# Graph-quantile layer on one core: half-row gather columns for the later pairs of batches, finishing by pairs, the last pair turned by chunks, and a top fold from moved signs

## The chip, the cores and the metric

One NeuronCore of a Trainium2 chip runs the whole kernel in one launch. The metric is the device time of one execution in microseconds (us), the median of several runs. Engines by their profile names: PE (TensorE matmul, PEld its weight loads), DVE (VectorE), ACT (ScalarE), POOL (GpSimd), SP (SyncE, issues loads). A "q" behind a name (SPq, ACTq) is that engine's instruction queue issuing a DMA.

## The reference

There are 8 batches of 1024 nodes with 64 channels, and a 0/1 adjacency of 1024 x 1024 per batch (about 4 neighbours a node). For each batch:

```python
h   = maximum(layernorm(x), 0)
adj = dilate(adj)            # self loops; nodes of over 10 neighbours lose every skip-th one, both ways
agg = 0.25*q25 + 0.5*q50 + 0.25*q75   # interpolated quantiles of h over each node's neighbours, per channel
out = x + mask * (relu((h + agg) @ W1 + b1) @ W2 + b2)
```

## The kernel before

Rows of a batch are ordered by degree, so that 128-row tiles with the same cap on neighbours can be sorted by one network. The work is a fixed list of steps (STEPS): list 0, 1, 2, 3, sort 0, list 4, 5, sort 1, list 6, 7, sort 2, sort 3. A list step handles one batch, a sort step one pair of batches; in sort g the pair g-1 is finished in between, and the last pair behind everything. All engines follow this order, each in its own program, with semaphores between them.

**A list step** (one batch). ACT takes the sign of each adjacency tile (L951), PE folds four quarters of a row into one number of bits (fold_pair, L1155 to L1160), DVE takes the eight largest (top_entries). From degree counts DVE makes the one-hot matrix of the order (make_hot, L587), PE moves the row records by it (move_rows, L1194, and move_low, L1207). The tile with most neighbours, "top", needs 16 entries: DVE scales the one-hot four times (L645, top_hot) and PE folds the signs through it with 32 matmuls of 256 columns (fold_top, L1169). DVE then makes lists of neighbours (list_top, list_sorted, nidx at L735) and, inside list_rows, the layer-norm statistics of the next batch (L573 to L578); ACT finishes those (normalise, L962 to L971) after its remaining signs, between own_values and tents. ACT's order in a list step is: three signs, mid_part (L983), a sign, sorted_records, two signs, own_values, two signs, normalise, high_part, tents.

**A sort step** (one pair). POOL gathers neighbour rows from a table in DRAM with one indirect DMA per slot and 128-row tile (L533), by classes of tiles: CLASSES gives first tile, number of tiles, slots, spare wires. That is 43 gathers a batch, 344 in all. DVE runs min and max networks over each class (sort_class, L768 and L777), ACT multiplies each wanted rank of each tile by its weight (weigh, L1024), PE sums the ranks into a PSUM bank of eight tiles, "chunk" (sum_class, L1229), and the sum is split into three bf16 parts: ACT copies it (split_sums, L1040), PE subtracts the copy (L1236), twice over.

**Finishing a batch** (whole_batch on PE, half_out on ACT): per quarter of 256 nodes, 8 + 8 matmuls turn the parts back into node order and channel-major form (L1250, L1254), two add the node's own value (L1257), ACT copies two results (L1059, L1060), PE multiplies by W1 in two steps (L1269, L1270), ACT applies relu, PE multiplies by W2 (L1275, L1277), ACT masks (L1075), DVE adds x (finish, L791), ACT issues the store (L1083). DVE makes the one-hot for it beforehand (back_order). In sort g, batch 2g-2 is finished ahead of class 0's weighing, batch 2g-1 ahead of class 1's, on PE and ACT alike:

```python
for k in range(NK):          # PE; ACT does half_out, weigh, split_sums in the same places
    if k < len(back):
        whole_batch(back[k])
    ...
    sum_class(i, k)
```

## Time and profile before

| what | value |
|---|---|
| median of 3 runs | 586.02 us (584.05 to 586.12) |
| the profiled execution, its own time | 588.19 us |
| its span in the trace | 586.5 us |
| granted TensorE clock, mean of the span | 0.787 of full speed |
| busy: PE, DVE, ACT, POOL | 427.7, 449.2, 278.0, 377.1 us |

The span is the time between the first and the last instruction of the trace; the profiled time has 1.7 us around it. No engine is busy all the time, so what counts is which one is waited for in each stage. L numbers are lines of the kernel before.

### The profile page before, as it was taken

What the parts mean: (1) busy time and instruction counts of PE and PEld (TensorE: products, weight loads), DVE (VectorE), ACT (ScalarE), POOL (GpSimd) and SP (SyncE); (2) the same over time, 40 slices, a digit from 0 to 9 for tenths busy, and PEclk for the clock granted to TensorE, in tenths of its full rate; (3) what the DMA queues carried; (4) which work ended last, traced back from release to release, by engine and by line L of the source; (5) the groups of instructions that cost most, each with busy time, mean ns of one, the idle gap of its engine ahead of it and who ended that gap; (6) DMA issues with size and microseconds to landing.
All of it is one profiled execution on the core that took longest, in us unless ns stands there. A gap on an engine that the chain in (4) does not pass through costs nothing.

```text
span 586.5 us, 10949 instructions
## 1 busy us (share of the span) xinstructions
PE 427.7 (73%) x3523; PEld 303.9 (52%) x3523; DVE 449.2 (77%) x1803; ACT 278.0 (47%) x842; POOL 377.1 (64%) x389
## 2 busy tenths in 40 slices
PE   3486969680064877839898767839798699987995
PEld 1273737370052554627675446536576467755674
DVE  3689998999999399999996189799999978842100
ACT  5566373734065725452527635212536826376332
POOL 5005777777777777777777787777777777740000
PEclk9997867686565877768777879687787787976978
DMA  8975975786114466672122361321412151112002
GB/s 276 272 285 147 142 240 170 193 144 208 25 22 25 23 170 203 185 196 55 25 24 22 27 203 27 60 53 33 23 26 25 21 99 24 25 20 53 20 0 40
DMA packets 56962, 56.20 MB, mean 96 GB/s; under 512 B 41284, under 2 KB 43204, under 8 KB 56900
## 3 DMA queue, kind: packets, MB, share of 16 engines
q1 hardware_dynamic: 12612, 35.77, 17.9%
q0 software_dynamic: 11008, 11.29, 17.0%
q10 hardware_dynamic: 33280, 8.39, 6.6%
q8 instruction: 30, 0.49, 0.3%
q14 instruction: 32, 0.26, 0.2%
HBM read 49.13 MB, written 6.29 MB: 95 GB/s over the span
## 4 chain that ended last, share of the span: by engine, by line
DVE 44%; PE 39%; ACT 8%; issue 4%; DMA 3%; SPq 2%; ACTq 0%; DVEq 0%
PE ps L1229 9%; DVE arena L768 8%; DVE arena L777 7%; PE ps L1250 5%; ACT arena L1024 5%; PE ps L1254 5%; DVE onehot L587 5%; PE ps L1169 4%; DMA adj_ring<-in_adj 3%; PE ps L1277 3%; PE ps L1269 3%; PE ps L1270 3%; PE ps L1257 2%; ACT parts L1040 2%; PE ps L1275 2%
## 5 line engine op out<-in xcount | busy, mean ns | idle before, releaser
L533 POOL DMA_INDIRECT arena<-table,nidx x344 | 369.2, 1073 | 144.4 <-issue 104.5
L1229 PE MATMUL ps<-arena,ident 128*128 128x128 f32 (+1 forms) x280 | 80.1, 460 | 59.0 <-ACT arena L1024 58.9
L768 DVE TENSOR_TENSOR arena<-arena 128x128 f32<-128x128 f32 (+1 forms) x416 | 110.4, 310 | 15.3 <-DMA arena<-table,nidx 9.7
L777 DVE TENSOR_TENSOR arena<-arena 128x128 f32<-128x128 f32 (+1 forms) x392 | 103.5, 306 | 1.2
L1229 PEld LDWEIGHTS ps<-arena,ident 128*128 128x128 f32 x280 | 60.6, 282 | 77.5 <-issue 44.5
L1024 ACT ACTIVATE arena<-arena,wgt 128x64 f32<-128x64 f32 x352 | 85.3, 336 | 30.7 <-DVE arena L777 30.7
L951 ACT ACTIVATE signs<-adj_ring,below 128x1024 f16<-128x1024 f32 x64 | 73.1, 1149 | 12.1 <-DMA adj_ring<-in_adj 11.4
L1250 PE MATMUL ps<-onehot,parts 128*128 128x256 f16 x256 | 42.0, 319 | 13.8 <-issue 9.9
L1157 PE MATMUL ps<-signs,eyes 128*128 128x256 f16 x256 | 50.9, 336 | 0.0
L1059 ACT ACTIVATE o_sb<-ps 128x256 f32<-128x256 f32 x32 | 12.3, 383 | 79.7 <-PE ps L1257 79.7
L587 DVE TENSOR_SCALAR onehot<-descend,srec 128x1024 f16<-128x1024 f16 x64 | 26.2, 479 | 29.4 <-PE ps L1257 29.4
L1169 PE MATMUL ps<-signs,top_hot 128*128 128x256 f16 x256 | 45.0, 358 | 0.0
L1254 PE MATMUL ps<-onehot,parts 128*64 128x256 f16 x256 | 40.3, 310 | 0.0
L1250 PEld LDWEIGHTS ps<-onehot,parts 128*128 128x128 bf16 x256 | 27.2, 114 | 23.4 <-issue 17.8
L1169 PEld LDWEIGHTS ps<-signs,top_hot 128*128 128x128 f16 x256 | 32.0, 128 | 12.6 <-issue 1.8
L1254 PEld LDWEIGHTS ps<-onehot,parts 128*64 128x64 bf16 x256 | 29.0, 124 | 10.3 <-issue 8.5
L1207 PE MATMUL ps<-h_low,onehot 128*128 128x64 bf16 x1024 | 31.7, 194 | 2.7 <-ACT srec L987 2.7
L966 ACT ACTIVATE xh<-xh,shift,scale 128x64 f32<-128x64 f32 x64 | 22.1, 427 | 24.0 <-DVE shift L584 24.0
L1207 PEld LDWEIGHTS ps<-h_low,onehot 128*128 128x128 f16 x1024 | 30.7, 99 | 3.7 <-ACT srec L987 3.7
L623 DVE MAX8 ent<-ps 128x8 f32<-128x256 f32 x32 | 13.4, 420 | 23.3 <-PE ps L1157 23.3
L987 ACT ACTIVATE srec<-ps 128x88 f32<-128x88 f32 x8 | 1.9, 243 | 61.3 <-PE ps L1194 61.3
L1157 PEld LDWEIGHTS ps<-signs,eyes 128*128 128x128 f16 x256 | 23.2, 111 | 15.0 <-issue 6.3
(161 smaller groups left out, 621.3 us busy)
## 6 DMA issues: line engine op xcount, KB each, us to landing
adj_ring<-in_adj SPq DMA_DIRECT2D x64, 512.0 KB, 5.2
arena<-table,nidx POOLq DMA_INDIRECT x344, 2.8
table<-xh ACTq DMA_DIRECT2D x8, 256.0 KB, 2.7
h_rows<-xh ACTq DMA_DIRECT2D x8, 256.0 KB, 3.4
xr<-in_x ACTq DMA_DIRECT2D x8, 256.0 KB, 3.8
out<-yb ACTq DMA_DIRECT2D x8, 256.0 KB, 3.9
xh<-in_x SPq DMA_DIRECT2D x1, 256.0 KB, 3.0
table<-padrow SPq DMA_DIRECT2D x8, 0.2 KB
```

The costliest lines, as they stand in the source:

```text
L533: pool.indirect_dma_start(out=wires(g, k)[:, s, r * len(GROUPS[g]) + i, :], out_offset=None, in_=tables[b][:, :], in_offset=bass.IndirectO ...
L587: return note(nc.vector.tensor_scalar(onehot[:, t, :], descend[:, :], scalar, None, ALU.is_equal), hot_ready)
L768: mins.append(note(nc.vector.tensor_tensor(G[:, mn, :, :], G[:, sa, :, :], G[:, sb_, :, :], ALU.min)))
L777: last = note(nc.vector.tensor_tensor(G[:, mx, :, :], G[:, sa, :, :], G[:, sb_, :, :], ALU.max), sorted_ready if (depth, j) == ends else None)
L951: act.activation(signs[:, t % NSIGN, :], adj_ring[:, c % NRING, t % CH, :], ACT.Sign, bias=below[:, 0:1], accum_out=acc[:, t:t + 1]).then_ ...
L1024: last = act.activation(col, col, ACT.Copy, scale=wgt[:, b % NB, r0 + t, r:r + 1])
L1157: last = nc.tensor.matmul(fold_ps[:, u % 2, s, :], eyes[:, q, :], signs[:, t % NSIGN, q * NF:(q + 1) * NF], start=False, stop=q == FOLD - 1)
L1169: last = nc.tensor.matmul(fold_ps[:, u % 2, 0, :], top_hot[:, q, t, :], signs[:, (b * T + t) % NSIGN, q * NF:(q + 1) * NF], start=False, s ...
L1207: last = nc.tensor.matmul(moved_ps[:, r // 4, r % 4, R_H:RW], onehot[:, t, r * P:(r + 1) * P], h_low[:, s, t, part, :], start=False, stop= ...
L1229: last = nc.tensor.matmul(bank[:, fill:fill + n, :], ident[:, :], G[:, where[r], :, :], start=first and r == 0, stop=False, skip_group_che ...
L1250: nc.tensor.matmul(bank[:, 0:NF], parts[:, where[r], 0:2 * C], onehot[:, r, cols], start=r == 0, stop=r == T - 1)
L1254: nc.tensor.matmul(low, parts[:, where[r], 2 * C:3 * C], onehot[:, r, cols], start=r == 0, stop=False, skip_group_check=True)
```

## The change

- **Classes.** Pair 0 is gathered as before. For pairs 1 to 3 a gather column holds 64 rows of either batch, at the same place of the degree order, so there are 16 columns a pair with finer caps (HALVED): 77 gathers a pair for 86. Both batches' lists must be there before the first gather. Lists, counts, own values are written in two halves of 64 partitions. The sort has 8 classes for 6 (248 min and max instructions a pair for 202, over 404 tile-columns for 470), the weighing 79 ACT instructions for 88.
- **Chunks.** A pair's 16 columns are summed in chunks of 7, 8 and 1 columns instead of 8 and 8. Each copy of a split is two instructions, one for each half of the partitions, each subtraction two matmuls; the other half of each part stays zero (cleared by POOL at the start, by DVE once in sort 1).
- **Finishing** is by halves of a pair: 16 columns x 3 parts = 48 matmuls of 512 node columns (both batches' channels on 128 output partitions), 4 for own values, one ACT copy, one W1 matmul of 512 columns per batch, 8 for W2. DVE makes 16 one-hots of 512 columns for a half.
- **The last pair** is turned by chunks inside sort 3 (turn_ahead), the rest of both halves goes together at the end.
- **The top fold**: PE moves the top tile's signs by the one-hot (move_top, 2 x 8 matmuls of 512 columns), ACT copies them to fp16 (top_signs, ahead of mid_part), PE folds them with 4 matmuls. The four DVE scalings go.
- **Statistics**: DVE keeps the mean; ACT squares (8 instructions a batch, with accumulation) and takes the root.
- x loads come as 8 DMAs for 2, b2 as 4 for 2, each reload of x and each store as 2 for 1.

```diff
-    CLASSES = [(0, 1, 14, 3), (1, 1, 7, 2), (2, 2, 5, 2), (5, 2, 3, 2), (4, 1, 4, 2), (7, 1, 2, 1)]
-    NK = len(CLASSES)
-    GROUPS = [[0, 1], [2, 3], [4, 5], [6, 7]]
+    WHOLE = [(0, 2, 14, 3), (2, 2, 7, 2), (4, 4, 5, 2), (10, 4, 3, 2), (8, 2, 4, 2), (14, 2, 2, 1)]
+    HALVED = [(0, 1, 14, 3), (1, 2, 8, 2), (3, 1, 6, 2), (4, 3, 5, 2), (7, 3, 4, 2), (10, 3, 3, 2), (13, 2, 2, 1),
+              (15, 1, 1, 1)]
+    COLS = 2 * T
+    HP = P // 2
+    GROUPS = [(2 * g, 2 * g + 1) for g in range(B // 2)]
+    NG = len(GROUPS)
+    halved = [g > 0 for g in range(NG)]
+    classes = [HALVED if halved[g] else WHOLE for g in range(NG)]
...
+    def pieces(g, i):
+        if not halved[g]:
+            return [(slice(0, P), slice(0, P), i)]
+        there = slice(i * HP, (i + 1) * HP)
+        return [(there, slice(0, HP), 0), (there, slice(HP, P), 1)]
...
+        for k, (c0, n, _, _) in enumerate(classes[g]):
+            ends = k + 1 == len(classes[g]) or fill + n + classes[g][k + 1][1] > T
+            chunks[g, k] = (n_chunk, fill, fill == 0, ends)
+            turns_at[g, k] = at
+            fill, at = fill + n, at + n
+            if ends:
...
-        parts = sb("parts", [P, GC, 3 * C], BF16)
+        xc = sb("xc", [P, T, C], BF16)
+        parts = sb("parts", [P, COLS, 3, 2, C], BF16)
...
+                if halved[g]:
+                    for b in bs:
+                        lists_in(b)
+                    for k, (c0, n, _, _) in enumerate(classes[g]):
+                        if places[g, k][1]:
+                            pool.wait_ge(summed, places[g, k][1])
+                        gather(g, k, range(c0, c0 + n), tables[bs[0]])
+                    continue
...
-                step(nc.vector.tensor_tensor(xc[:, :, :], xb, over(less_mean[:, cut], [P, T, C]), ALU.add))
-                step(nc.vector.tensor_tensor(xc[:, :, :], xc[:, :, :], xc[:, :, :], ALU.mult))
-                step(nc.vector.tensor_reduce(var[:, cut], xc[:, :, :], axis=AX.X, op=ALU.add))
-                note(nc.vector.tensor_scalar(var[:, cut], var[:, cut], 1.0 / C, 1e-5, ALU.mult, ALU.add), var_ready)
+                note(nc.vector.tensor_scalar(less_mean[:, cut], less_mean[:, cut], -1.0 / C, None, ALU.mult), mean_ready)
...
-                dve.wait_ge(*hot)
-                for q in range(FOLD):
-                    note(nc.vector.tensor_scalar(top_hot[:, q, :, :], onehot[:, :, 0:P], float(512 << q), None,
-                                                 ALU.mult), top_hot_ready)
...
+                for there, here, odd in pieces(g, i):
+                    last = note(nc.vector.tensor_scalar(nidx[there, g % 2, :, odd, :], lists[here, :, :], -1.0,
+                                                        float(table_at[b] + N), ALU.mult, ALU.add),
+                                idx_ready if odd or not halved[g] else None)
...
+            def back_order(f):
+                g, half = f // 2, f % 2
+                keys = descend[:, half * N // 2:(half + 1) * N // 2]
+                if f == 2 * NG - 1:
+                    for c in range(COLS):
+                        make_hot(late_hot[:, c, :], keys, own_at[:, g, c // 2, c % 2:c % 2 + 1], late_ready)
+                    return
+                hot_user_done(dve, use_of["finish", f])
+                for c in range(COLS):
+                    make_hot(half_hot(f)[:, c, :], keys, own_at[:, g, c // 2, c % 2:c % 2 + 1], hot_ready)
...
+            def clear_parts():
+                dve.wait_ge(turned, 2)
+                note(nc.vector.memset(parts[HP:P, :, :, 0, :], 0.0))
+                note(nc.vector.memset(parts[0:HP, :, :, 1, :], 0.0), parts_clear)
...
+                    if i == NG - 1 and 3 <= k < 5:
+                        back_order(2 * i + k - 3)
...
+                for t in range(b * T, (b + 1) * T):
+                    act.activation(xc[:, t % T, :], rows_h(b)[:, t % T, :], ACT.Square, bias=less_mean[:, t:t + 1],
+                                   accum_out=var[:, t:t + 1]).then_inc(squared, 1)
...
+            def top_signs(b):
+                for half in range(2):
+                    act.wait_ge(top_moved, 2 * b + half + 1)
+                    act.activation(top_sign[:, half * 512:(half + 1) * 512], ps[:, half, :],
+                                   ACT.Copy).then_inc(top_in, 1)
...
+                for r in range(ranks_of(g, k)):
+                    for c in range(n):
+                        col = wire(g, k, where[r])[:, c, :]
+                        last = act.activation(col, col, ACT.Copy, scale=wgt[:, g % 2, c0 + c, r:r + 1])
...
+                n = fill + classes[g][k][1]
+                z = turns_at[g, k] + classes[g][k][1]
+                act.wait_ge(parts_clear, min(g, 1) + 1)
                 if g >= 1:
+                    act.wait_ge(turned, 2 * g)
                 bank = ps[:, 4 + c % 2, :].rearrange("p (t c) -> p t c", t=T)
+                act.wait_ge(summed, class_no[g, k] + 1)
                 for part in range(3):
                     if part:
                         act.wait_ge(part_less, 2 * c + part)
                     for i in range(2):
+                        if halved[g]:
+                            rows = slice(i * HP, (i + 1) * HP)
+                            last = act.activation(parts[rows, z - n:z, part, i, :], bank[rows, 0:n, :], ACT.Copy)
+                        else:
+                            last = act.activation(parts[:, z - n + i:z:2, part, i, :], bank[:, i:n:2, :], ACT.Copy)
+                    last.then_inc(part_out, 1)
...
+            def turned_half(f):
+                act.wait_ge(turned, f + 1)
+                act.activation(turned_sb(f), ps[:, 6 + f % 2, :], ACT.Copy).then_inc(turned_out, 1)
+            def hidden_half(f, i):
+                act.wait_ge(hidden, 2 * f + i + 1)
+                act.activation(hidden_sb(f, i), hidden_bank(f, i), ACT.Relu,
+                               bias=b1s[:, 0:1]).then_inc(hidden_out, 1)
+            def y_half(f):
+                g, half = f // 2, f % 2
+                if g >= 1:
+                    act.wait_ge(out_done[half], 32 * g)
+                act.wait_ge(y_ready, f + 1)
+                for i in range(2):
+                    for t in range(T // 2):
+                        at = (2 * g + i) * T + half * T // 2 + t
+                        last = act.activation(yb[:, half, i, t, :], y_bank(f)[:, i, t, :], ACT.Copy,
+                                              scale=mask[:, at:at + 1])
+                last.then_inc(y_out, 1)
...
+                    top_signs(i)
                     mid_part(i)
...
+            last = [2 * NG - 2, 2 * NG - 1]
+            for f in last:
+                reload_x(f)
+            for f in unstored:
+                store(f)
+            for f in last:
+                turned_half(f)
+            for i in range(2):
+                for f in last:
+                    hidden_half(f, i)
+            for f in last:
+                y_half(f)
+            for f in last:
+                store(f)
+            for half in range(2):
+                act.wait_ge(out_done[half], 32 * NG)
...
+            def move_top(b):
+                use = use_of["list", b]
+                for half in range(2):
+                    pe.wait_ge(fold_free, unit_no(b, PAIRS - 2 + half) + 1)
+                    for t in range(T):
+                        pe.wait_ge(hot_ready, hots_through[use] + t + 1)
+                        last = nc.tensor.matmul(ps[:, half, :], onehot[:, t, 0:P],
+                                                signs[:, (b * T + t) % NSIGN, half * 512:(half + 1) * 512],
+                                                start=t == 0, stop=t == T - 1)
+                    last.then_inc(top_moved, 1)
...
+                pe.wait_ge(top_in, 2 * (b + 1))
                 nc.tensor.matmul(fold_ps[:, u % 2, 0, :], ones_h[0:2, :], key_rows[:, :], start=True, stop=False)
+                for q in range(FOLD):
+                    last = nc.tensor.matmul(fold_ps[:, u % 2, 0, :], eyes[:, q, :], top_sign[:, q * NF:(q + 1) * NF],
+                                            start=False, stop=q == FOLD - 1)
...
+                    n += fill
                     for part in range(2):
                         pe.wait_ge(part_out, 3 * c + part + 1)
+                        for i in range(2):
+                            last = nc.tensor.matmul(bank[:, 0:n, :], minus[:, :], parts[:, z - n:z, part, i, :],
+                                                    start=False, stop=(part, i) == (1, 1), skip_group_check=True)
+                        last.then_inc(part_less, 1)
...
+            def turn_columns(f, a, z):
+                g, half = f // 2, f % 2
+                bank = ps[:, 6 + half, :]
+                for o in range(a, z):
+                    for part in range(3):
+                        nc.tensor.matmul(bank, parts[:, o, part, :, :], half_hot(f)[:, order[g][o], :],
+                                         start=o == 0 and part == 0, stop=False, skip_group_check=True)
+            def turn_own(f):
+                g, half = f // 2, f % 2
+                for t in range(T // 2):
+                    last = nc.tensor.matmul(ps[:, 6 + half, t * P:(t + 1) * P], xh[:, g, half * T // 2 + t, :, :],
+                                            ident[:, :], start=False, stop=t == T // 2 - 1, skip_group_check=True)
                 last.then_inc(turned, 1)
...
+            def hide(f, i):
+                pe.wait_ge(turned_out, f + 1)
+                nc.tensor.matmul(hidden_bank(f, i), w1s[:, i, :], turned_sb(f), start=True,
+                                 stop=True).then_inc(hidden, 1)
+            def y_rows(f):
+                y = y_bank(f)
+                for i in range(2):
+                    nc.tensor.matmul(y[:, i, :, :], ones_f[0:1, :], b2s[:, :, :], start=i == 0, stop=False,
+                                     skip_group_check=True)
+                for i in range(2):
+                    if i and f < 2 * NG - 2:
+                        pe.wait_ge(hidden_out, 2 * f + 2)
+                    for t in range(T // 2):
+                        last = nc.tensor.matmul(y[:, i, t, :], hidden_sb(f, i)[:, t * P:(t + 1) * P], w2s[:, :],
+                                                start=False, stop=(i, t) == (1, T // 2 - 1), skip_group_check=True)
+                last.then_inc(y_ready, 1)
+            def turn_ahead(k, a):
+                z = turns_at[NG - 1, k] + classes[NG - 1][k][1]
+                if a == 0:
+                    pe.wait_ge(hot_ready, hots_through[-1])
+                    pe.wait_ge(late_ready, COLS)
+                    pe.wait_ge(y_out, 2 * NG - 2)
+                pe.wait_ge(part_out, 3 * (chunks[NG - 1, k][0] + 1))
+                for f in (2 * NG - 2, 2 * NG - 1):
+                    turn_columns(f, a, z)
+                return z
...
+            def whole_half(f):
+                g = f // 2
+                pe.wait_ge(hot_ready, hots_through[use_of["finish", f] + 1])
                 pe.wait_ge(part_out, 3 * chunks_through[g])
-                half_batch(b, 0)
-                half_batch(b, 1)
+                if f >= 1:
+                    pe.wait_ge(y_out, f)
+                turn_columns(f, 0, COLS)
+                turn_own(f)
+                hide(f, 0)
+                hide(f, 1)
+                pe.wait_ge(hidden_out, 2 * f + 1)
+                y_rows(f)
...
+                    if i == NG - 1 and due and (k >= due[0] + 2 or k == len(classes[i]) - 1):
+                        turned_to = turn_ahead(due.pop(0), turned_to)
                     sum_class(i, k)
-            for b in GROUPS[-1]:
-                whole_batch(b)
+                    if i == NG - 1 and chunks[i, k][3]:
+                        due.append(k)
+            last = [2 * NG - 2, 2 * NG - 1]
+            turn_ahead(due.pop(0), turned_to)
+            for f in last:
+                turn_own(f)
+            pe.wait_ge(flag_ready, 1)
+            pe.wait_ge(self_in, B)
+            pe.wait_ge(fold_free, B * UNITS)
+            for i in range(2):
+                for f in last:
+                    hide(f, i)
+            for f in last:
+                pe.wait_ge(hidden_out, 4 * NG)
+                y_rows(f)
```

## Rows read from the trace of the kernel before

**Rows 1.** The page's chain that ended last, shares of the span by engine
```profile
DVE 44%; PE 39%; ACT 8%; issue 4%; DMA 3%; SPq 2%; ACTq 0%; DVEq 0%
```
**Rows 2.** Gathers: POOL group (count, busy, mean, idle before), waits, last one (start, length)
```profile
L533 POOL DMA_INDIRECT arena<-table,nidx x344 | 369.2, 1073 | 144.4 <-issue 104.5 <-DVE nidx L735 39.9
...
DVE arena L768 <- DMA arena<-table,nidx: 9.7, 3, 6.5
...
521.37 1.07 POOL L533 DMA_INDIRECT arena<-table,nidx  x1 [0.31 <-issue]
```
**Rows 3.** Timeline of DVE in list step 3: start us, length us, what, count
```profile
116.41 1.50 DVE L645 TENSOR_SCALAR top_hot<-onehot 128x1024 f16<-128x1024 f16 x4
...
120.11 0.67 DVE L655 TENSOR_TENSOR h_low<-res,h_low 128x512 bf16<-128x512 f32 x1
...
121.66 0.69 DVE L575 TENSOR_TENSOR xc<-xh,less_mean 128x512 f32<-128x512 f32 x1
...
124.30 0.42 DVE L665 MAX8 top_ent<-ps 128x8 f32<-128x256 f32 x1
```
**Rows 4.** Timeline of ACT in list step 3 (in brackets: idle before, releaser)
```profile
108.09 2.76 ACT L966 ACTIVATE xh<-xh,shift,scale 128x64 f32<-128x64 f32 x8 [3.07 <-DVE shift L584]
...
117.14 0.62 ACT L983 ACTIVATE h_low<-res 128x512 bf16<-128x512 f32 x1
```
**Rows 5.** Timeline of PE: top fold of list 2, last fold and top fold of list 3
```profile
88.61 6.59 PE L1169 MATMUL ps<-signs,top_hot 128*128 128x256 f16 x32
...
114.63 1.03 PE L1157 MATMUL ps<-signs,eyes 128*128 128x256 f16 x4
...
118.36 5.39 PE L1169 MATMUL ps<-signs,top_hot 128*128 128x256 f16 x32
```
**Rows 6.** Timeline of PE: starts of finishing batches 2, 3, 4, and batch 5
```profile
396.25 1.87 PE L1250 MATMUL ps<-onehot,parts 128*128 128x256 f16 x8 [3.01 <-DVE onehot L587]
...
426.73 1.04 PE L1250 MATMUL ps<-onehot,parts 128*128 128x256 f16 x8
...
470.51 1.86 PE L1250 MATMUL ps<-onehot,parts 128*128 128x256 f16 x8 [0.89 <-ACT parts L1040]
...
497.48 1.04 PE L1250 MATMUL ps<-onehot,parts 128*128 128x256 f16 x8
498.45 1.06 PE L1254 MATMUL ps<-onehot,parts 128*64 128x256 f16 x8
...
502.28 0.70 PE L1269 MATMUL ps<-o_sb,w1s 128*128 128x256 f32 x2
...
505.21 0.66 PE L1277 MATMUL ps<-w2s,h_sb 128*128 128x64 f32 x4
```
**Rows 7.** Timeline of ACT, end of sort 3: weighing, a split, weighing
```profile
516.53 8.21 ACT L1024 ACTIVATE arena<-arena,wgt 128x64 f32<-128x64 f32 x34
...
526.68 0.60 ACT L1040 ACTIVATE parts<-ps 128x512 bf16<-128x512 f32 x1 [0.48 <-PE ps L1236]
...
528.25 7.26 ACT L1024 ACTIVATE arena<-arena,wgt 128x64 f32<-128x64 f32 x30
```
**Rows 8.** Groups: two ACT copies of 256 columns, over 128 and over 64 partitions
```profile
L1059 ACT ACTIVATE o_sb<-ps 128x256 f32<-128x256 f32 x32 | 12.3, 383 | 79.7 <-PE ps L1257 79.7
L1060 ACT ACTIVATE l_sb<-ps 64x256 f32<-64x256 f32 x32 | 11.7, 365 | 0.0
```
**Rows 9.** DVE: sort groups by shape, and one-hots of a finish (timeline)
```profile
L768 DVE TENSOR_TENSOR arena<-arena 128x128 f32<-128x128 f32 x348 | 84.1, 289 | 12.6 <-DMA arena<-table,nidx 8.0
...
L768 DVE TENSOR_TENSOR arena<-arena 128x256 f32<-128x256 f32 x68 | 26.4, 421 | 2.8 <-DMA arena<-table,nidx 1.7
...
527.96 3.24 DVE L587 TENSOR_SCALAR onehot<-descend,srec 128x1024 f16<-128x1024 f16 x8
```
**Rows 10.** The tail: ACT's queue issuing two stores, DVE's last add
```profile
539.36 1.75 ACTq L1083 DMA_DIRECT2D out<-yb  x2
...
581.14 0.69 DVE L791 TENSOR_TENSOR yb<-yb,xr 128x512 f32<-128x512 f32 x1 [20.97 <-ACT yb L1075]
```

579 lines of the change are left out of this document (257 added, 322 removed).

## The prediction

> **What bounds the kernel now.** First the chain of work that ended last [rows 1]: DVE has 44% of it, PE 39%, ACT 8%, POOL none. Yet the gathers look like the bound: 344 of them take 369.2 us busy and 104.5 us of issue gaps, 1.377 us apiece, so the queue runs without a pause from 48.7 us (522.4 less 473.7) to the last one at 521.37 [rows 2]. Who waited for them decides it: DVE's waits on gathers are 9.7 us in all [rows 2], and in the last sort ACT's weighing from 516.53 to 524.74 follows the finish of batch 5 on PE, with the next split right behind [rows 6, 7]. So the gathers run beside the path, with little to spare at the very end.
>
> The path has two kinds of stages. In the list steps DVE is busy nearly throughout. In the sorts PE and ACT take turns, each idle while the other works: PE finishes a batch, ACT weighs class 0, PE finishes the second batch, ACT weighs the rest and splits the sums with PE. Sort 2 lasts from 396.25 to 470.51, its parts being 30.5 us to the second finish at 426.73 and 43.8 us from there [rows 6]. Sort 3 and the tail take 116.0 us, from 470.51 to the end of the span at 586.5.
>
> **The change, part by part.** *Gathers.* Three pairs save 9 gathers each, 27 x 1.377 = 37 us of POOL. Since the lists arrive by DVE's order and not by POOL's, I book nothing: group 1 would end near 274 us, group 2 near 380, then POOL waits for list 7, and the last rows come near 500, long before the last sort needs them. The gain is only that DVE's small waits vanish. The longer constant work on POOL lies ahead of its first wait of 39.9 us [rows 2].
>
> *List steps.* DVE loses 1.4 us of one-hot scaling and 2.2 us of statistics (three instructions like the one at 121.66, 0.69 each, and a small one) [rows 3]. But a wait takes their place. With the scaling gone DVE is ready for h_low (L655) 2.2 us after 116.41, at 118.6. That instruction needs ACT's mid_part, which now stands in ACT's queue behind the two copies of the moved top signs. The move can start at about 115.8, when the last fold ends (114.63 + 1.03 [rows 5]); it streams 8192 columns, as the old fold did in 5.39 and 6.59 us [rows 5]. Bounds: 16 matmuls at 0.228 (below) are 3.6 us, at the low clock 6.8. I take 4.6, below 5.39 because the pause before the top fold goes: end at 120.4. One 512-column copy of 0.60 as in [rows 7] and latency: 121.1; mid_part 0.62 [rows 4]: 121.7; h_low, the remaining statistics and weights: 123.5, where list_top began at 124.30 [rows 3]. The fold of the moved signs ends before that. Index lists in two halves cost 0.2. ACT's eight squares, priced like the eight relus of 2.76 [rows 4] with 0.1 apiece for accumulation, take 3.5 us where ACT had 3.07 us of slack [rows 4]; the tents, now for pairs, give the rest back. Net -0.6 a list, -4.2 for seven; ends -1.6 and +1.6 a list. In list 0 the squares lie in the open (+3.5) and the gain covers part: +1.5, ends 0 and 3.5. Six more small loads and six x loads on SP lie ahead of adjacency loads; that is within these ends.
>
> *Sort 0.* Same classes; each copy becomes two of half the columns and each subtraction two matmuls, 0.6 a split: +1.2.
>
> *A finish.* At the high level a matmul of 256 columns starts every 0.121 us (497.48 to 498.45, eight) [rows 6]. For 512 columns the ends are 0.213 (the columns at 2.4 GHz) and 2 x 0.121; I take 0.228. So 48 are 10.9 us. A half turns 24,576 columns where a batch turned 16,384. Own values: 8 f32 instructions at 0.16 (W2's are 0.15 to 0.17 [rows 6]), 1.3. The copy of 0.60, formerly beside the next quarter's matmuls, is open: 0.85. W1: one step for two, 2 x 1.1 (256 columns took 0.63 [rows 6]; ends 0.9 and 1.3). Bias and W2 3.6, masking on ACT 2.1, formerly half of it beside PE. Sum 21.0 at the high level, where batch 5 took 19.05 (497.48 to 516.53 [rows 6, 7]). So half the W1 work and half the own values are given back by half as many columns again.
>
> *Sorts 1 and 2.* First half: the 16 one-hots cost 4.0 us (eight of double width took 3.24 [rows 9]; ends 3.2 and 6.5), +0.8; the finish starts cold, the first eight matmuls taking 1.87 for 1.04 [rows 6], for which I add 2.2; class 0 is weighed by 12 instructions for 24, 2.9 us at 0.241 (8.21/34 [rows 7]), with 0.6 for PE. Sum 27.5 for 30.5. The old stretch also waited for DVE's sort of class 0: 109 instructions at 0.242 (84.1/348); 64-wide ones cost some 0.07 less, by the slope from 84.1/348 to 26.4/68 for 128 columns more [rows 9], so that cover is gone and not missed. Second half: 21.0, then 67 weighings (16.1) and three splits. An old split took 3.5 us (524.74 to 528.25 [rows 7]), two of them 7.0. A copy over 64 partitions costs what one over 128 does, 365 against 383 ns [rows 8]. So each of three copies grows by 0.5, each of two subtractions by 0.21: 5.4 for 8 columns, 5.1 for 7, 2.9 for one, 13.4 in all. Sum 50.5 for 43.8. Net +3.7, twice: +7.4. DVE's sort keeps its length (46 instructions more, 14% fewer elements) and stays beside this, as does its clearing of the parts.
>
> *Sort 3 and tail*, from its first turn: first half and class 0 25.6, second finish 21.0, classes 1 to 3 8.4, split 5.1, class 4 2.9 with its sums 0.4 (63.4); 42 matmuls of chunk 0 9.6, half of it beside ACT's weighing; sums and split of chunk 1 7.2 (80.2); its 48 matmuls 10.9; last sum and split 2.7 (93.8). ACT then issues four reloads and four stores, 5.5 us by two for 1.75 [rows 10] and cheaper reloads, while PE turns one column and the own values in 4.0: 99.3. Copy 0.7, four W1 matmuls 4.4, relu 0.9, W2 of both halves 7.2, masking 2.1 (114.6); from the last add to the end 5.4 (581.14 to 586.5 [rows 10]) and 0.5 for the second store: 120.5 for 116.0, +4.5.
>
> **Sum.** +1.5 - 4.2 + 1.2 + 7.4 + 4.5 = +10.4 on the profiled 588.19, 598.6. That execution was 2.17 above the median of 586.02, so 596.4 against the median; I say 596.
>
> *The clock, weighed.* A row first: after a wait of 3.01 us the turning matmuls ran at 0.23 each, 1.2 GHz, and at 0.12, 2.4 GHz, in batch 5 [rows 6]; and the fold matmuls, nearly unbroken to 115.66, still ran at 0.26 [rows 5]. The Trainium skill (TensorE: Matmul & The Clock Gate, section "HAM oscillation — how this bites in real kernels") advises to run matmuls together instead of in short groups between waits, since every such wait costs a slow start. By that rule the unbroken blocks of this change would keep the high level, and the sum would be rival 2's; the fold row bears it out only in part.
>
> **Rivals.** 1, the forecast: 56%.
> 2, the other side: TensorE stays at 2.4 GHz from the fold through the move, and in the turns. Place: the seven later lists, where the move takes 3.6 us for 4.6 (-7.0), the cold starts of three finishes (-5.5), and 0.216 a turning matmul on the path (-4): 580. It decides where the move starts within a fraction of a us behind the fold and is at 0.23 a matmul. For it: no pause is left there. Against it: the fold row. 22%.
> 3, the gathers set the time after all: 586 - 37 = 549. Against it: 9.7 us of waits [rows 2]. 4%.
> 4, the move runs wholly at the low level, as nearly in list 2 (6.59 [rows 5]): +2.2 for seven lists, 612. 10%.
> 5, the split halves are not paid for (copies over half the partitions cost half): three sorts at 4.2 less, 584. Against it [rows 8]. 8%.
>
> **Numbers.** About 0.5% (2.9 us) is what a measurement can tell from no change. Faster: rival 3, three quarters of rival 2, some of 5 and of 1: 0.25. Same: the rest of 2, half of 5, a tenth of 1: 0.14. Slower: 0.61. The range 579 to 609 takes in rivals 2 and 5 and the ends of the unknown prices; it leaves out rival 3, most of 4 and the low end of 2.
>
> **What would show it.** Right: DVE waits at L655's successor for ACT some 3 us a list; the list step is within 1 us of its length; POOL waits once, for list 7; each split has six copies and takes 5 us; from sort 3's first turn to the end 118 to 123 us. Wrong: moving matmuls at 0.22 from their start (rival 2), a sort that waits for gathers (rival 3), or lists longer by 2 us (rival 4).

## The result and the profile after

The changed kernel takes 611.69 us (median of 4 executions, 611.02 to 613.55) where the kernel before takes 585.03 in the same comparison: ratio 1.046, 95% interval 1.0426 to 1.0495. It is slower, as forecast, but by 26.7 us (25.4 between the two profiled executions) where 10.4 were forecast, and beyond the range of 579 to 609. The profiled execution took 613.55 with a span of 611.8; L numbers from here on are lines of the kernel named. The medians of the runs e1 to e12 below are over all executions; without the one slow execution each of e4 (611.69), e5 (1230.61) and e6 (1904.60) they are 603.95, 578.54 and 593.78, and the ratios leave these three out.

Where the time came from is seen by cutting both timelines at the same places: the first turning matmul of each sort on PE, and list 6's first counting matmul of line L1183 before, L1303 after.

| stage, us | before | forecast | after |
|---|---|---|---|
| lists 0 to 5 and sort 0, to sort 1's first turn | 260.33 | +0.5 | 263.88 (+3.6) |
| sort 1, to list 6's count | 76.85 | +2.9 | 81.72 (+4.9) |
| lists 6 and 7, to sort 2's first turn | 59.07 | -0.4 | 59.64 (+0.6) |
| sort 2 | 74.26 | +2.9 | 79.55 (+5.3) |
| sort 3 and tail, to the end of the span | 115.99 | +4.5 | 127.01 (+11.0) |

(The forecast of 0.8 us for longer one-hots stands in the lists here, because DVE makes them ahead of the first turn.) The chain of the page hardly differs from [rows 1]:

```profile
DVE 42%; PE 39%; ACT 9%; issue 5%; DMA 2%; ACTq 1%; SPq 1%; DVEq 0%
```

POOL's group of gathers and PE's group of moving matmuls on the page, and a wait of POOL and one of DVE from the view of waits (who waits for whom: us in all, times, longest), against [rows 2]:

```profile
L600 POOL DMA_INDIRECT arena<-table,nidx x317 | 329.3, 1039 | 158.5 <-issue 96.0
...
L1280 PE MATMUL ps<-signs,onehot 128*128 128x512 f16 x128 | 41.0, 492 | 4.2 <-DVE ent L697 4.2
```

```profile
POOL arena L600 <- DVE nidx L806: 62.5, 2, 36.6
...
DVE h_low L724 <- ACT h_low L1082: 26.2, 8, 3.9
```

27 gathers fewer and 40 us less of them, and POOL waits once after its start, 25.9 us, for list 7. None of it reaches the end. DVE's new wait for h_low is 3.3 us a list. In list 3 (timelines of PE and DVE, against [rows 3, 5]) the 16 moving matmuls take 5.60 us, 0.35 each (over all eight lists 41.0 us for 128, 0.32 each), and the top list begins 0.85 us later than before, as much as the list's count is late (0.87):

```profile
116.97 5.60 PE L1280 MATMUL ps<-signs,onehot 128*128 128x512 f16 x16 [0.43 <-DVE ent L697]
...
123.75 0.69 DVE L724 TENSOR_TENSOR h_low<-res,h_low 128x512 bf16<-128x512 f32 x1 [3.77 <-ACT h_low L1082]
...
125.15 0.43 DVE L734 MAX8 top_ent<-ps 128x8 f32<-128x256 f32 x1
```

Sort 2, second half, is where the new form of a split shows (timeline of ACT; in brackets the idle time before and who ended it), against [rows 7]:

```profile
452.18 8.48 ACT L1125 ACTIVATE arena<-arena,wgt 128x64 f32<-128x64 f32 x35
462.37 1.09 ACT L1146 ACTIVATE parts<-ps 64x448 bf16<-64x448 f32 x2 [1.71 <-PE ps L1346]
464.10 1.09 ACT L1146 ACTIVATE parts<-ps 64x448 bf16<-64x448 f32 x2 [0.65 <-PE ps L1355]
465.83 1.09 ACT L1146 ACTIVATE parts<-ps 64x448 bf16<-64x448 f32 x2 [0.65 <-PE ps L1355]
...
474.87 1.19 ACT L1146 ACTIVATE parts<-ps 64x512 bf16<-64x512 f32 x2 [0.66 <-PE ps L1346]
477.19 1.20 ACT L1146 ACTIVATE parts<-ps 64x512 bf16<-64x512 f32 x2 [1.13 <-PE ps L1355]
479.51 1.20 ACT L1146 ACTIVATE parts<-ps 64x512 bf16<-64x512 f32 x2 [1.12 <-PE ps L1355]
...
482.43 0.45 ACT L1146 ACTIVATE parts<-ps 64x64 bf16<-64x64 f32 x2 [1.11 <-PE ps L1346]
```

The three splits take 4.55, 5.84 and 2.07 us, from the first copy to the next work of ACT. And the tail, from the chain in order of time (start, us, what), against [rows 10]:

```profile
567.27 12.63 PE ps L1365 x48
...
582.17 0.17 ACTq L1155
...
586.67 0.56 ACTq L1188
587.28 0.61 ACT o_sb L1159
588.02 4.53 PE ps L1377 x6
...
599.21 2.00 PE ps L1383 x4
601.21 3.62 PE ps L1389 x16
```

ACT's eight DMA issues hold the copy of the turned halves until 587.28, and PE waits for that copy ahead of its W1 step (timeline of PE):

```profile
588.02 1.45 PE L1377 MATMUL ps<-o_sb,w1s 128*128 128x512 f32 x2 [2.30 <-ACT o_sb L1159]
```

The W2 step of 16 matmuls (L1389) then takes 3.6 us, where the halves in the sorts took 2.00.

### The profile page after: what moved, and what is told of

The parts are those of the page before. It is cut to its first block, busy times and chain, and to the rows that moved or that the text cites. A ratio compares the mean times of both kernels' runs of the same rounds, so it can differ in the third digit from the quotient of the medians.

```text
span 611.8 us, 10097 instructions
## 1 busy us (share of the span) xinstructions
PE 428.8 (70%) x3183; PEld 262.8 (43%) x3183; DVE 439.9 (72%) x1944; ACT 293.9 (48%) x893; POOL 342.6 (56%) x379
## 4 chain that ended last, share of the span: by engine, by line
DVE 42%; PE 39%; ACT 9%; issue 5%; DMA 2%; ACTq 1%; SPq 1%; DVEq 0%
PE ps L1365 12%; PE ps L1346 9%; DVE arena L848 8%; PE ps L1280 7%; DVE onehot L661 6%; DVE arena L857 6%; ACT parts L1146 3%; PE ps L1389 2%; PE ps L1355 2%; PE ps L1377 2%; DMA adj_ring<-in_adj 2%; ACT arena L1125 2%; ACT yb L1174 1%; PE ps L1303 1%; PE ps L1383 1%
## 5 line engine op out<-in xcount | busy, mean ns | idle before, releaser
L600 POOL DMA_INDIRECT arena<-table,nidx x317 | 329.3, 1039 | 158.5 <-issue 96.0
L1346 PE MATMUL ps<-arena,ident 128*128 128x64 f32 (+3 forms) x306 | 78.8, 437 | 65.6 <-ACT arena L1125 64.9
L1365 PE MATMUL ps<-onehot,parts 128*128 128x512 f16 x336 | 88.9, 432 | 18.0 <-issue 11.4
L848 DVE TENSOR_TENSOR arena<-arena 128x64 f32<-128x64 f32 (+3 forms) x392 | 91.6, 270 | 5.8
L857 DVE TENSOR_TENSOR arena<-arena 128x64 f32<-128x64 f32 (+3 forms) x381 | 88.0, 266 | 1.0
L1125 ACT ACTIVATE arena<-arena,wgt 128x64 f32<-128x64 f32 x301 | 74.0, 350 | 27.4 <-DVE arena L857 27.3
L1045 ACT ACTIVATE signs<-adj_ring,below 128x1024 f16<-128x1024 f32 x64 | 72.8, 1140 | 9.9 <-DMA adj_ring<-in_adj 8.5
L1159 ACT ACTIVATE o_sb<-ps 128x512 f32<-128x512 f32 x7 | 4.2, 597 | 94.4 <-PE ps L1371 89.5
L1146 ACT ACTIVATE parts<-ps 64x448 bf16<-64x448 f32 (+2 forms) x54 | 24.2, 449 | 44.6 <-PE ps L1346 31.7
L1280 PE MATMUL ps<-signs,onehot 128*128 128x512 f16 x128 | 41.0, 492 | 4.2 <-DVE ent L697 4.2
L661 DVE TENSOR_SCALAR onehot<-descend,own_at 128x512 f16<-128x512 f16 x112 | 30.5, 348 | 17.8 <-PE ps L1371 17.8
L696 DVE MAX8 ent<-ps 128x8 f32<-128x256 f32 x32 | 13.4, 420 | 22.3 <-PE ps L1268 22.3
L1355 PE MATMUL ps<-parts,minus 128*128 128x512 bf16 (+2 forms) x44 | 13.8, 404 | 21.9 <-ACT parts L1146 18.8
L848 DVE TENSOR_TENSOR arena<-arena,selfv 128x128 f32<-128x128 f32 (+3 forms) x96 | 27.9, 292 | 1.2
```

The costliest lines, as they stand in the source:

```text
L600: pool.indirect_dma_start(out=wire(g, k, s)[:, c - classes[g][k][0], :], out_offset=None, in_=table[:, :], in_offset=bass.IndirectOffsetOn ...
L661: return note(nc.vector.tensor_scalar(to, keys, scalar, None, ALU.is_equal), made)
L848: mins.append(note(nc.vector.tensor_tensor(wire(g, k, mn), wire(g, k, sa), wire(g, k, sb_), ALU.min), sorted_ready if ends else None))
L857: last = note(nc.vector.tensor_tensor(wire(g, k, mx), wire(g, k, sa), wire(g, k, sb_), ALU.max), sorted_ready if final and j == tops[-1] e ...
L1045: act.activation(signs[:, t % NSIGN, :], adj_ring[:, c % NRING, t % CH, :], ACT.Sign, bias=below[:, 0:1], accum_out=acc[:, t:t + 1]).then_ ...
L1125: last = act.activation(col, col, ACT.Copy, scale=wgt[:, g % 2, c0 + c, r:r + 1])
```

## The experiments

Twelve kernels ran, each timed against the kernel before. Stages as in the table above, from each profile, in us:

| kernel | median | ratio to before, interval | to first turn | sort 1 | lists 6, 7 | sort 2 | sort 3, tail |
|---|---|---|---|---|---|---|---|
| after | 611.69 | 1.046, 1.0426 to 1.0495 | 263.9 | 81.7 | 59.6 | 79.6 | 127.0 |
| e1 | 607.61 | 1.0353, 1.0302 to 1.0404 | 260.5 | 81.7 | 59.6 | 79.6 | 122.5 |
| e2 | 599.48 | 1.0214, 1.0163 to 1.0265 | 258.6 | 74.8 | 58.6 | 73.6 | 132.0 |
| e3 | 610.54 | 1.0382, 1.0325 to 1.0438 | 264.3 | 81.8 | 59.9 | 79.5 | 123.9 |
| e4 | 606.48 | 1.0358, 1.028 to 1.0436 | 259.6 | 80.3 | 61.1 | 75.0 | 123.0 |
| e5 | 579.71 | 0.9884, 0.9804 to 0.9965 | 259.4 | 74.9 | 58.5 | 73.2 | 110.8 |
| e6 | 593.89 | 1.0108, 1.0071 to 1.0146 | 263.7 | 75.5 | 60.5 | 72.8 | 119.9 |
| e7 | 598.14 | 1.0167, 1.0086 to 1.0248 | 271.2 | 74.7 | 59.2 | 72.2 | 119.0 |
| e8 | 577.54 | 0.9856, 0.9794 to 0.9918 | 253.5 | 74.4 | 58.2 | 72.7 | 114.6 |
| e9 | 563.93 | 0.9611, 0.9583 to 0.9638 | 255.2 | 71.7 | 58.0 | 70.0 | 107.7 |
| e10 | 603.87 | 1.0293, 1.0257 to 1.033 | 258.5 | 80.8 | 59.3 | 78.4 | 126.7 |
| e11 | 605.69 | 1.034, 1.0308 to 1.0373 | 265.1 | 81.7 | 59.8 | 79.5 | 117.7 |
| e12 | 561.19 | 0.9602, 0.9579 to 0.9624 | 253.3 | 71.6 | 58.0 | 70.0 | 105.6 |

The column to the first turn scatters by 6.5 us between profiles whose code up to there is the same or nearly so (after, e1 to e6, e11); in after, e1, e3 and e11, whose sorts 1 and 2 are the same, those columns agree within 0.2. So what an edit does to a sort is read from its own column. (The expectation of e9 takes e8's first turn to be at 254.7 us; in the trace it is at 253.48.)

### The halved columns: e2, e5, e6

```diff
-    halved = [g > 0 for g in range(NG)]
+    halved = [False for g in range(NG)]
```

> The changed kernel with no halved columns: all four pairs are gathered as pair 0 is (WHOLE), 27 gathers more, chunks of 8 and 8, two splits for three. Theory: the halved columns cost what the third split and its lags cost in a sort (about 5 to 6 us less without them), but they also shorten DVE's sort of class 0 (15.7 us; whole it took 26 us), which then ends behind the first half's finish and gives some 6 us back a sort; the tail loses 2.7 us. So 604 to 614 us, likeliest 609. Rival: the splits alone made the sorts longer, and class 0's sort stays hidden: 5 us less for each of three sorts, 597 us. Second rival: the gathers count after all, and 37 us more of them show: over 618 us.

Sorts 1 and 2 fell by 6.9 and 6.0 us, near the first rival, but sort 3 and tail rose by 5.0. The likeliest case had the two sides even; in sort 1 the first half grew by 4.2 us only (12 weighings more, and 2.5 us of waiting for DVE's class 0) and the second fell by 11.1. The rise in sort 3 is one wait, for the gathers (DVE's wait of e2, and PE behind it):

```profile
DVE arena L848 <- DMA arena<-table,nidx: 27.6, 2, 27.0
```

```profile
506.22 5.66 PE L1346 MATMUL ps<-arena,ident 128*128 128x128 f32 x24 [21.98 <-ACT arena L1125]
```

The edit had taken pair 0's order of gathers along, batch by batch, so class 0 of batch 7 stood behind all of batch 6. e5 issues them class by class:

```diff
+                turns = [(k, i) for i in range(2) for k in range(len(classes[g]))]
+                if g:
+                    turns.sort()
+                for k, i in turns:
...
+                    gather(g, k, range(c0 + i, c0 + n, 2), tables[bs[i]])
```

> The kernel with whole columns of the second run, with the gathers of pairs 1 to 3 issued class by class for both batches in turn, as the kernel before issues them, and not batch by batch. Theory: in that run sort 3 waited 22 us for class 0 of batch 7, whose gathers stood behind all of batch 6; all else there was the change without halved columns, with sorts 1 and 2 of 74.8 and 73.6 us (81.7 and 79.6 with halved columns). Then sort 3 and tail fall from 132.0 to some 112 us and the time to 580 us, below the kernel before. Rival: the 27 gathers more are late in this order too, spread over the classes: 588 to 596 us.

579.71 us: the theory, and the rival is out. Sort 3 and tail are 110.8, DVE waits 2.3 us for gathers in all. The change without its halved columns is therefore faster than the kernel before, by 1.2% (interval 0.4 to 2.0%), with all 344 gathers in it. Its sort 2 has a first half of 30.5 us and a second of 42.7, the change 26.6 and 52.9. What costs 10.3 us in the second half, e6 tells in part. It lays the sums of both batches into one half of the parts, so that it no longer computes the layer and only prices the split:

```diff
                         if halved[g]:
-                            rows = slice(i * HP, (i + 1) * HP)
-                            last = act.activation(parts[rows, z - n:z, part, i, :], bank[rows, 0:n, :], ACT.Copy)
+                            if i == 0:
+                                last = act.activation(parts[:, z - n:z, part, 0, :], bank[:, 0:n, :], ACT.Copy)
...
-                        for i in range(2):
+                        halves = 1 if halved[g] else 2
+                        for i in range(halves):
```

> The changed kernel with halved columns, but each part of a split is one copy over 128 partitions and each subtraction one matmul over the first half of the parts; the sums of both batches of pairs 1 to 3 then lie in one half, so that their outputs mix. Theory: the split in halves is what a sort pays: its three splits took 4.55 + 5.84 + 2.07 = 12.5 us and should take 2.65 + 2.75 + 1.8 = 7.2, 5.3 less in each of three sorts: some 596 us. Rival: a copy over 64 partitions costs half one over 128, and the third chunk is the cost: within 2 us of 611.

593.89 us: the theory. Sort 2's splits in e6 (ACT):

```profile
456.13 0.54 ACT L1146 ACTIVATE parts<-ps 128x448 bf16<-128x448 f32 x1 [1.59 <-PE ps L1346]
457.12 0.54 ACT L1146 ACTIVATE parts<-ps 128x448 bf16<-128x448 f32 x1 [0.46 <-PE ps L1356]
458.12 0.54 ACT L1146 ACTIVATE parts<-ps 128x448 bf16<-128x448 f32 x1 [0.46 <-PE ps L1356]
...
466.48 0.60 ACT L1146 ACTIVATE parts<-ps 128x512 bf16<-128x512 f32 x1 [0.66 <-PE ps L1346]
```

One copy over 128 partitions takes 0.54 us where two over 64 take 1.09, and the wait for the subtraction is 0.46 for 0.65: by the same marks as above the three splits take 2.43, 2.65 and 1.3 us, 6.4 for 12.5. Sort 2 fell by 6.7, its first half stayed at 26.6. So of the 10.3 us the split in halves costs 6.7; the other 3.6 go with the third chunk and three weighings more, and no run parts them. Against this 3.9 are gained in the first half. The split in halves alone exceeds the growth of sorts 1 and 2 (4.9 and 5.3). In sort 3 and tail e6 is 7.1 us below the change and e5 16.2: e5 has no chunk of one column at the end, so ACT's eight DMA issues (542.58 to 547.01) lie beside the last 48 turning matmuls (from 543.28), and PE has no wait ahead of W1.

### The list steps: e7, e8, e10

e7 is the kernel before with the raw-sign fold alone (move_top, top_signs and the four matmuls come as in the change):

```diff
-                for q in range(FOLD):
-                    note(nc.vector.tensor_scalar(top_hot[:, q, :, :], onehot[:, :, 0:P], float(512 << q), None,
-                                                 ALU.mult), top_hot_ready)
...
+                    top_signs(i)
                     mid_part(i)
...
+                    move_top(i)
                     fold_top(i)
```

e8 moves one step besides:

```diff
+                if b + 1 < B:
+                    statistics(b + 1)
                 dve.wait_ge(mid_ready, b + 1)
                 dve.wait_ge(res_ready, b + 1)
                 note(nc.vector.tensor_tensor(h_low[:, s, :, 1, :], res[:, :, :], h_low[:, s, :, 0, :], ALU.subtract),
                      low_ready)
-                if b + 1 < B:
-                    statistics(b + 1)
```

> The kernel before with one part of the change: the top signs are moved raw and folded with four matmuls, the DVE scalings go; statistics, columns and finishing stay. Theory: DVE is ready for h_low 1.4 us sooner and waits for ACT's mid_part, which now stands behind the two copies of the moved signs, and the statistics of 2.2 us come after that wait; a list step is -0.2 to +0.6 us: 584 to 591 us. Rival: the move runs at the high clock level and takes 3.6 us: 1 us less for each of eight lists, 577 to 579 us.

> The same as the run before it with one step moved: DVE makes the statistics of the next batch ahead of its wait for h_low, not behind it. Theory: the wait of about 3 us is filled with these 2.2 us, the top list begins 1.2 to 1.7 us sooner in each list step: 573 to 577 us, faster than both kernels. Rival: the moved rows from PE, which begin only 0.5 us sooner, end last in the list step: 581 to 584 us.

e7 lost 11.5 us on the kernel before, more than either case: from list 2 to list 3 a list step took 31.3 us for 29.7. The move itself took 4.95 us in list 3. The list step of the expectation, -0.2 to +0.6 us, implies an open wait of 1.2 to 2.0 us behind the 1.4 saved, and 3.05 was measured (24.4 by 8). e8 won 9 us on before and 20.6 on e7. The waits of DVE in e7 and in e8:

```profile
DVE h_low L652 <- ACT h_low L980: 24.4, 8, 4.0
```

```profile
DVE h_low L654 <- ACT h_low L980: 4.9, 3, 4.1
```

The same instructions in another order: the raw-sign fold turns 1.5 us of DVE work [rows 3] into 3 us of DVE waiting, and is worth having only where something fills it. The change had the filling in hand and gave it to ACT. e10 gives it back, by e8's move and this:

```diff
+                step(nc.vector.tensor_tensor(xc[:, :, :], xb, over(less_mean[:, cut], [P, T, C]), ALU.add))
+                step(nc.vector.tensor_tensor(xc[:, :, :], xc[:, :, :], xc[:, :, :], ALU.mult))
+                step(nc.vector.tensor_reduce(var[:, cut], xc[:, :, :], axis=AX.X, op=ALU.add))
...
-                    act.activation(xc[:, t % T, :], rows_h(b)[:, t % T, :], ACT.Square, bias=less_mean[:, t:t + 1],
-                                   accum_out=var[:, t:t + 1]).then_inc(squared, 1)
```

> The changed kernel with one edit: the squares of the layer norm go back from ACT to DVE, ahead of DVE's wait for h_low. Theory: list 0 loses the squares that lay in the open there (2.8 us), and in each later list the wait of 3 to 4 us takes in the statistics, with what stands behind it now, 0.5 to 0.9 us less a list: 603 to 606 us. Rival: the statistics fill the wait exactly, the later lists keep their length, and only list 0 gains: 609 us.

603.87 us, the theory, and 7.8 below the change. The wait for h_low fell to

```profile
DVE h_low L730 <- ACT h_low L1081: 5.6, 5, 3.0
```

and list 0's count came at 21.36 us for 24.88: 3.5 us of the squares had lain open there.

### The order within a half: e4

```diff
+                    if k == 1 and back:
+                        weigh(i, 1)
+                        weigh(i, 2)
+                        half_out(back[1])
```

> The changed kernel with one edit in ACT's order: in sorts 1 to 3 the weighings of classes 1 and 2 (20 instructions) stand ahead of the second half's copies, in the 15 to 17 us in which ACT now waits for PE's turning. Theory: what made the sorts longer is that a half is one block, in which PE and ACT wait for each other in turn; 20 weighings at 0.242 leave the path, 4 to 5 us a sort: 598 us, between 596 and 602. Rival: the sums on PE or DVE's sort of class 3 end last in the second half anyway, at most 1 us a sort: 608 to 612 us.

606.48 us, between the two; the four executions spread from 600.69 to 611.69, and the profiled one is the fastest. The stages say why it falls short of the theory: sort 2 fell by 4.6 us and sort 3 with the tail by 4.0, as in the theory, sort 1 by 1.4. There DVE, which clears the parts in that sort (two instructions of 1.34 us each), had not sorted class 3 when ACT came to it (timeline of e4's ACT):

```profile
310.66 3.69 ACT L1125 ACTIVATE arena<-arena,wgt 128x64 f32<-128x64 f32 x15 [2.90 <-DVE arena L857]
```

So a half in one block leaves ACT idle on the path: after the change its copies waited 89.5 us in all for the turning, time in which weighing can be done (group of the page).

```profile
L1159 ACT ACTIVATE o_sb<-ps 128x512 f32<-128x512 f32 x7 | 4.2, 597 | 94.4 <-PE ps L1371 89.5
```

The copies of the kernel before waited 79.7 us [rows 8], so most of this wait is older than the change, and e4's gain does not show that the blocks made it.

### The tail: e1, e3, e11

e1 issues the reloads and stores ahead of the last class's split, e3 turns all 96 behind the last split, e11 is e1 with W1 and relu taken half by half:

```diff
+                    if i == NG - 1 and k == len(classes[i]) - 1:
+                        for f in (2 * NG - 2, 2 * NG - 1):
+                            reload_x(f)
+                        for f in back:
+                            store(f)
                     split_sums(i, k)
```

```diff
-                    if i == NG - 1 and due and (k >= due[0] + 2 or k == len(classes[i]) - 1):
-                        turned_to = turn_ahead(due.pop(0), turned_to)
...
-            turn_ahead(due.pop(0), turned_to)
+            turn_ahead(due.pop(), 0)
```

```diff
-            for i in range(2):
-                for f in last:
-                    hide(f, i)
-            for f in last:
-                pe.wait_ge(hidden_out, 4 * NG)
+            for f in last:
+                for i in range(2):
+                    hide(f, i)
+            for f in last:
+                pe.wait_ge(hidden_out, 2 * f + 2)
```

> The changed kernel (611.7 us) with one edit: the eight DMA issues of ACT in the tail (four reloads of x, four stores of the pair before) stand ahead of the last class's split, where ACT waits 12.6 us for PE, and no more ahead of the copy of the turned halves. Theory: these issues hold that copy, PE idles 2.3 us for it and then runs the W1 and W2 steps at the low clock level. Then the copy comes 1.4 us sooner and the stretch from the first W1 matmul to the last W2 matmul falls from 16.8 to about 11.5 us: some 606 us. Rival: TensorE would run at the low level there in any case (the turning before it is not all at the high one): only the 1.4 us, 610 us.

> The changed kernel without turn_ahead: the 96 turning matmuls of the last pair all stand behind its last split, unbroken. Theory: turning ahead hides nothing, for the sums of classes 4 to 7 wait on PE behind it; at 0.235 us each the 96 end about 1 us later than now, but ACT's eight DMA issues then lie beside them, PE has no wait of 2.3 us and keeps the high level in the W1 and W2 steps (5 us less): 606 to 609 us. Rival: half of the turning was hidden beside ACT's weighing, and showing it costs 8 to 10 us: 615 to 620 us.

> The first run's kernel (the eight DMA issues early, 607.6 us) with one more edit: in the tail PE and ACT take the W1 steps and relus half by half, so that PE no longer waits 1.08 us for the fourth relu ahead of W2. Theory: that pause is what drops the clock level in the W2 steps, which then take 2 x (1.1 + 2.0) us as in the halves before; 1.1 + 3.8 us less: 602 to 603 us. Rival: the W2 steps by themselves do not hold the high level and fall to the low one all the same: only the pause goes, 606 to 607 us.

e1's tail is 4.5 us shorter, where some 6 were expected. The wait and the slow W1 steps are gone, W2 is slow as it was (PE of e1):

```profile
582.19 1.10 PE L1378 MATMUL ps<-o_sb,w1s 128*128 128x512 f32 x2
...
588.00 3.14 PE L1390 MATMUL ps<-w2s,h_sb 128*128 128x64 f32 x16
...
593.07 3.68 PE L1390 MATMUL ps<-w2s,adj_ring 128*128 128x64 f32 x16
```

So the theory held for W1 and fell for W2. e3's stage is 3.1 us shorter than that of the change: turning ahead hides nothing, the rival of 8 to 10 us is out. Its median of 610.54 is above the theory's 606 to 609 all the same: W1 took 3.7 us and was fast, and of the W2 steps the second again took 3.68. e11's tail is 117.7, 4.8 less than e1's, with both W2 steps at 2.00 us; but its median is only 1.9 below e1's. The profile's list part happens to be the longest with this list code, and in the other executions the gain may be smaller. In the kernel with all edits (e12) the same order leaves no pause at all ahead of W2, and the second step is slow again:

```profile
544.13 2.00 PE L1396 MATMUL ps<-w2s,h_sb 128*128 128x64 f32 x16
546.06 1.67 PE L1390 MATMUL ps<-b2s,ones_f 1*128 1x256 f32 x4
547.65 3.67 PE L1396 MATMUL ps<-w2s,adj_ring 128*128 128x64 f32 x16
```

The fall of the level in W2 needs no pause; what the edit does is to begin W2 sooner. What sets the fall off stays open.

### All findings together: e9, e12

e9 is e5 with the statistics of e10 and class 1 weighed early; e12 adds the tail's order of e11. Of new lines there are only:

```diff
+                    if k == 1 and back:
+                        weigh(i, 1)
+                        half_out(back[1])
```

> The changed kernel with whole columns and gathers in turn (579.7 us), with the statistics back on DVE ahead of its wait for h_low, and with the weighing of class 1 ahead of the second half's copies on ACT. Theory: the three costs found are separate and their savings add. Stages by the runs before this: first turn at 254.7 us, sort 1 74.9, lists 6 and 7 58.3, sort 2 73.2, sort 3 and tail 110.8, less 14 weighings of 0.242 in each of three sorts, of which sort 1 shows less because DVE's sort is close behind: 8 us in all; span 564, time 566 to 568 us. Rival: with the stages shorter the gathers become the bound of sort 3, and the time stays at 572 to 576 us.

> The kernel of all findings (563.9 us) with the same edit of the tail's order. Theory: 1.1 + 3.3 us less, 559 to 560 us. Rival: the level falls all the same and only the pause goes: 562.5 to 563 us.

563.93 us (566 to 568 were expected) and 561.19 us: the savings add, and the changed kernel, mended, is 4% faster than the kernel before (0.9602, 0.9579 to 0.9624). e12 lies between its theory and its rival, as the rows above show: its sorts 1 and 2 are those of e9 within 0.1 us, and its sort 3 and tail are 2.1 shorter.

## Why the prediction was right in sign and wrong in size

**Right.** The gathers (37 us booked at nothing): 40 us less of POOL and no gain, and e5, with all of them again, is faster; they count only when put in the wrong order (e2). DVE's wait of some 3 us a list: 3.3. List steps within 1 us of their length, but for the first, which is 1.3 shorter: from count to count 27.75, 28.93, 28.70 after, 29.05, 29.04, 29.66 before. The first half of sorts 1 and 2, 26.7 from the first turn (27.5 less the 0.8 of one-hots): 26.3 and 26.6. A turning matmul at the high level, taken as 0.228: 0.219 (10.52 us for 48 in e5's sort 2). The second half to its weighing, 21.0: 20.3 (431.86 to 452.18). Six copies a split. Rivals 2 and 4 are out, since the move ran at 0.32 us a matmul on average, between the 0.22 of the one and the 0.43 (6.8 by 16) of the other; rival 3 by e5; rival 5 by e6. That rival 4 names 612, nearly the measured time, is luck: it puts 15 us into the seven later lists, and they are not where the time went.

**Sorts 1 and 2, +2.0 and +2.4 over the forecast.** The first step that failed is the 13.4 us of splits in "Sum 50.5 for 43.8". The forecast takes a split from the end of the weighing ahead of it to ACT's next work: 3.5 us before, and 5.1, 5.4 and 2.9 after. Between these marks the three splits of sort 2 took 6.3 us (from 460.66), 6.5 (from 474.21) and 3.2 (from 481.32), 16.0 in all; the 12.5 above leaves out ACT's waits for PE's last sums. The other terms came near: 20.3 for 21.0 to the weighing, and 16.3 for 16.1 of weighing. Two waits for PE make most of the 2.6 us. Ahead of the split of seven columns ACT waited 1.71 us, ahead of the old ones 0.85 and 0.64 (timeline of ACT before, sort 2):

```profile
456.96 0.60 ACT L1040 ACTIVATE parts<-ps 128x512 bf16<-128x512 f32 x1 [0.85 <-PE ps L1229]
...
467.50 0.60 ACT L1040 ACTIVATE parts<-ps 128x512 bf16<-128x512 f32 x1 [0.64 <-PE ps L1229]
```

In the split of eight columns ACT waited 1.13 and 1.12 us for the two subtractions, 0.48 before [rows 7], which is 0.65 more apiece where 0.21 was booked. The granted clock was 0.50 from 477 to 480 us. The finish ahead of the splits was not the mistake: that of batch 3, in the old stretch, took 21.2 us (426.73 to 447.89), longer than the 19.05 of batch 5 from which the prices come, and the new one is 0.8 shorter. So the growth of the second half, 9.15 us (52.93 for 43.78), is that of the splits, 16.0 for 6.9; the shorter finish and three weighings more cancel.

**The split in halves.** Copies by 0.5 apiece were booked, and they grew by 0.6 (1.19 for 0.60 at eight columns). But the forecast held the new splits against two old ones of 7.0 and did not ask what the same finish would cost without halved columns: e5's sorts are 6 to 7 us shorter.

**Sort 3 and tail, +6.5.** To chunk 0's turning 65.1 us went by for 63.4; 1.0 of that is the first half, which the forecast has at 25.6 here and at 26.7 in the sorts before, without a reason. (Half of chunk 0's turning is called hidden there, yet all of it is added; by e3 nothing is hidden.) The 48 matmuls of chunk 1 took 12.6 for 10.9, the first 24 of them 7.46 us, the others 5.34. The second step that failed is "four W1 matmuls 4.4, relu 0.9, W2 of both halves 7.2": 16.8 us from 588.02 to 604.81 for 12.5, W2 10.4 of them for 7.2. These were priced at the high level throughout, by rows of matmuls that follow closely on others. The granted clock in both windows of the tail, of the change (0.52 of full speed is the lower of the two levels, 1.2 GHz, nearly throughout):

```profile
567.00:582.00 15.00, 13.49 (x56) 5.97 (x56) 0.00 (x0) 1.71 (x8) 0.00 (x0) 0.85 0.00 0
...
595.00:605.00 10.00, 9.81 (x39) 8.33 (x37) 0.69 (x1) 1.83 (x9) 0.00 (x0) 0.52 0.01 2
```

(columns: the stretch, its length, busy time of PE, PEld, DVE, ACT and POOL with their counts, granted clock, DMA share, GB/s.) That ACT's issues would stand in front of the copy was forecast, 5.5 us of them, and 4.8 were measured; that PE would be at the low level behind them was not. e1 shows that without the wait W1 is fast; why W2 is slow stays open.

**Lists and sort 0, +3.1; lists 6 and 7, +1.0.** List 0 is 3.2 us later at its count, within the ends of 0 and 3.5 but 1.7 over the 1.5 that was booked. Lists 1 to 3 give 2.4 back. From list 3's count to sort 1's first turn 2.7 us are lost where 0.2 were forecast. How much of that is the change is open: e1 and e4, whose code up to there is the same, reach the first turn at 260.5 and 259.6 us, and the forecast was 260.8. The open wait of 3 us was forecast and taken as it stood. With DVE's own work moved into it e8 is 20.6 us faster than e7; in the change, where that work had gone to ACT, e10 gains 7.8, of which 3.5 are the squares of list 0.

**The clock.** The forecast set the Trainium skill's advice against a row (TensorE: Matmul & The Clock Gate, section "HAM oscillation — how this bites in real kernels": matmuls together, not in short groups between waits). Unbroken blocks did not by themselves keep the level: over sort 2 the granted clock was 0.80 before, 0.76 after, and 0.87 in e5, whose blocks are those of the change:

```profile
396.00:470.00 74.00, 63.00 (x314) 45.13 (x314) 71.93 (x288) 37.51 (x134) 57.94 (x53) 0.80 0.24 25
```

```profile
405.00:485.00 80.00, 62.94 (x259) 38.66 (x260) 76.84 (x393) 34.51 (x119) 62.03 (x60) 0.76 0.15 25
```

```profile
393.00:466.00 73.00, 56.70 (x238) 32.91 (x237) 71.00 (x286) 32.43 (x122) 56.85 (x54) 0.87 0.24 25
```

## What to carry to other kernels

In a chain on which two engines take turns, price the waits at every step and not the instructions alone, and compare forecast and result between the same marks: a split counted from its first copy leaves out the wait ahead of it. When a step that hid nothing is removed and a wait takes its place, look first for work that can be moved into the wait, and do not give that work to another engine in the same change. And an edit that halves what each instruction covers (64 partitions for 128) doubles the instructions of every short chain behind it; count the steps of the chain, not the elements.

## What the runs showed of the hardware that was not expected

TensorE fell to the low level in the midst of a run of f32 matmuls of 64 columns with no idle time in the profile ahead of it: in e12 two equal W2 steps, one behind the other, took 2.00 and 3.67 us, and the granted clock was 0.50 from 547 to 552 us. The kernel before had such a fall in its tail already. There PE was busy for the whole of both windows, as the profile has it, and the granted clock went from 1.00 to 0.52:

```profile
544.00:558.70 14.70, 14.70 (x91) 10.36 (x90) 3.26 (x8) 5.38 (x16) 0.00 (x0) 1.00 0.01 1
558.70:562.20 3.50, 3.50 (x19) 2.52 (x19) 0.69 (x1) 0.52 (x2) 0.00 (x0) 0.52 0.00 0
```

The list part differed by several microseconds between profiles with the same code up to there (259.6 to 265.1 us to the first turn in the change, e1, e3, e4 and e11), where sorts 1 and 2 repeat within 0.2 us (in all of these but e4, whose edit is in them).
